# First attention: the values of each head half a round later, from the fourth round on

### What is the reference?

```
q, k, v = proj(wq), proj(wk), proj(wv)             # 16 heads of 64, 1024 tokens, width 128
scores  = where(causal, q @ k.T / 8, -inf)
out     = softmax(scores) @ v ;  y = out @ wo.T
x = layernorm(x + attention0(x)) ; x = layernorm(x + int8_linear(x))
x = layernorm(x + attention1(x)) ; x = layernorm(x + gated_ffn(x))
```

### What was edited?

In rounds from LATE on, the product of head 0 stands behind the small scores, where head 1's stood, and that of head 1 stands in the next round behind the big scores, where head 0's stood. The normalisation of a round's group moves from the end of that round to the end of the next. Before, this order held in rounds 28 to 31 only; now it holds in rounds 3 to 31. What follows round 31 is the same.

```diff
 ROUNDS = 4 * PAIRS
 LAG = 3
-LATE = ROUNDS - 4
+LATE = LAG
```

### What does the profiler show before the change?

One profiled execution on the slowest core, in us unless ns is written; L12 is line 12 of the kernel. 1 busy time (PEld: TensorE's weight loads), 2 busy tenths in 40 slices (PEclk: granted clock), 3 DMA queues, 4 the chain that ended last, 5 costly groups with the idle time before them and its releaser, 6 DMA issues.

```text
span 373.2 us, 10525 instructions; the slowest of 8 cores (365.7 to 373.2 us)
## 1 busy us (share of the span) xinstructions
PE 315.6 (85%) x3897; PEld 253.9 (68%) x3897; DVE 293.3 (79%) x773; ACT 282.6 (76%) x422; POOL 232.6 (62%) x205
## 2 busy tenths in 40 slices
PE   6798889798988799787887989977778999989994
PEld 5565667576766677665676879845556777788893
DVE  1988798878888689786897845889897889974872
ACT  2558889899998799986999843345779999972843
POOL 3067779696898779987599980110199998830000
PEclk9989899999999899998999999999999999999998
DMA  6355799999999979999999999002787999980000
GB/s 167 79 76 127 176 215 223 169 241 234 149 225 208 227 163 218 188 199 190 182 217 224 181 178 184 2 0 57 255 128 178 163 200 188 190 150 3 0 2 14
DMA packets 210034, 57.54 MB, mean 154 GB/s; under 512 B 199488, under 2 KB 208576, under 8 KB 209984
## 3 DMA queue, kind: packets, MB, share of 16 engines
q1 hardware_dynamic: 209456, 56.61, 82.1%
q10 hardware_dynamic: 528, 0.26, 0.3%
HBM read 7.97 MB, written 0.13 MB: 22 GB/s over the span
## 4 chain that ended last, share of the span: by engine, by line
PE 42%; DVE 20%; ACT 14%; DMA 13%; issue 7%; POOL 3%; DVEq 0%; POOLq 0%; ACTq 0%
DMA pT_job<-hl_job 11%; PE big L1025 8%; PE small L815 4%; POOL hl_job L768 3%; PE av L1032 3%; PE small L1025 3%; PE small L817 3%; PE small L816 3%; PE av L1033 2%; PE av L1034 2%; DVE q_lo L1316 2%; ACT p_job L1267 2%; DVE v_all L1359 2%; DVE probs L1428 2%; ACT hl_job L1265 2%
## 5 line engine op out<-in xcount | busy, mean ns | idle before, releaser
L768 POOL TENSOR_TENSOR hl_job<-p_job,hl_job 128x128 f16<-128x128 f32 (+7 forms) x128 | 160.5, 1289 | 35.8 <-DVE hl_job L1546 21.1
L1267 ACT ACTIVATE p_job<-p_job,neg_max 128x128 f32<-128x128 f32 (+7 forms) x128 | 92.0, 764 | 0.8 <-DVE neg_max L1415 0.8
L1415 DVE CUSTOM_DVE_ANT_0 p_job<-big,mask 128x1024 f32<-128x1024 f32 (+3 forms) x64 | 64.8, 1019 | 13.1 <-PE big L1025 10.3
L1032 PE MATMUL av<-v_all,pT_job 128*128 128x65 f16 x576 | 60.5, 194 | 10.3 <-DMA pT_job<-hl_job 9.6
L1032 PEld LDWEIGHTS av<-v_all,pT_job 128*128 128x128 f16 x576 | 53.2, 97 | 23.3 <-issue 21.0
L1265 ACT ACTIVATE hl_job<-p_job,neg_max 128x768 f16<-128x768 f32 (+3 forms) x60 | 58.7, 978 | 8.7 <-DVE neg_max L1415 6.5
L1033 PE MATMUL av<-v_all,pT_job 128*128 128x64 f16 x576 | 60.3, 195 | 0.0
L1034 PE MATMUL av<-v_all,pT_job 128*128 128x65 f16 x576 | 60.0, 194 | 0.0
L1034 PEld LDWEIGHTS av<-v_all,pT_job 128*128 128x128 f16 x576 | 53.8, 100 | 0.0
L1033 PEld LDWEIGHTS av<-v_all,pT_job 128*128 128x128 f16 x576 | 53.6, 98 | 0.1
L789 POOL TENSOR_TENSOR hl_two<-probs,hl_two 128x1024 f16<-128x1024 f32 (+1 forms) x28 | 46.3, 1660 | 3.5 <-ACT probs L1276 2.0
(11 more groups left out here) (354 smaller groups left out, 860.4 us busy)
## 6 DMA issues: line engine op xcount, KB each, us to landing
h_nat<-in_L_ffn_h_w SPq DMA_DIRECT2D x2, 1024.0 KB, 8.7
w_qk<-in_L_attn_Wqkv_w SPq DMA_DIRECT2D x3, 512.0 KB, 7.8
pT_job<-hl_job SPq DMA_TRANSPOSE x64, 5.3
w_nat<-in_L_ffn_w_w SPq DMA_DIRECT2D x3, 256.0 KB, 4.3
w_vo<-in_L_attn_wv SPq DMA_DIRECT2D x1, 512.0 KB, 7.5
w_vo<-in_L_attn_wo SPq DMA_DIRECT2D x1, 512.0 KB, 5.0
w_vo<-in_L_attn_Wo_w SPq DMA_DIRECT2D x1, 512.0 KB, 4.3
pT_two<-hl_two SPq DMA_TRANSPOSE x28, 4.2
```

What stands on the lines that cost most here:

```text
L768: nc.gpsimd.tensor_tensor(hl_of(n, e)[:, WIDTH + columns.start:WIDTH + columns.stop], p_of(n, e)[:, columns], hl_of(n, e)[:, columns], ALU ...
L1032: mm(out, ph, v[:, 0:D + 1], start=start, stop=False)
L1267: nc.scalar.activation(place, place, ACT.Exp, scale=-1.0, bias=bias).then_inc(exp_done, 1)
L1415: nc.vector.tensor_tensor_reduce(out=p_of(n, e)[:, columns], in0=(big, small)[size][e][:, 0:keys], in1=mask[:, S - keys:S], scale=-SCALE, ...
```

### How fast was the old version?

| | us |
|---|---|
| median of 3 runs (lowest to highest) | 372.73 (371.86 to 373.39) |
| the profiled execution, its own time | 374.97 |
| its span on the slowest core (core 6); all cores | 373.2; 365.7 to 373.2 |
| busy in the span: TensorE (matmul), VectorE, ScalarE, GpSimd | 315.6, 293.3, 282.6, 232.6 |
| share of the chain that ended last: PE, DVE, ACT, DMA | 42%, 20%, 14%, 13% |
| of it, the transposing DMA `pT_job<-hl_job` | 11% |
| that DMA, issue to landing, median of 64 | 5.3 |

### What was predicted before the run?

No engine was taken as clearly the limit in the first attention; engines wait briefly for one another. Of TensorE's 9.6 us of transfer waits, 4.2 us were taken as gain, giving 368.5 us, range 363.5 to 373.5.

### What happened to the run time?

Run time went down by 0.9%.

| | before | after |
|---|---|---|
| median, us (lowest to highest, 20 runs each) | 372.02 (370.03 to 383.04) | 369.35 (365.78 to 389.63) |
| ratio, 95% interval | 1 | 0.991 (0.9883 to 0.9937) |
| the profiled execution, its own time | 374.97 | 370.77 |
| its span on the slowest core | 373.2 (core 6) | 368.9 (core 1) |
| its mean span over the eight cores | 368.5 | 364.6 |

The change makes the kernel 0.9% faster, 3.3 us of 372.0. All ratios here leave disturbed runs out, so they need not be the quotient of the medians beside them.

A forecast was written before the change was run, and what follows sets the result against it.

The forecast's parts named there:

- TensorE's waits for the transfers: First attention, before value products: 9.6 us in 11 cases, longest 2.1 us; all should go, since products ask 3 us later.
- The normalisation, half a round later: End of a round: VectorE's 4.6 us wait for the product should go, as that product ended half a round before.
- somewhat under half of the 9.6 us: Share of TensorE's transfer waits in the first attention taken as gain: 4.2 us, to 368.5 us.
- The reasons given for taking less than half: First attention: VectorE and ScalarE have 3.6 and 1.6 us of 30 left; two transposes take 6.2 us of a 6.0 us round.
- The way to no gain or a loss: Removed wait becomes waits for scores and GpSimd, normalisation delays a score step: 374.5 us; chances within 0.5% 0.23, slower 0.15.
- `pT_job`, whose slot for head 1 is given back half a round later: Buffer claimed not to bind: its next transfer is issued only after GpSimd's last subtraction, later in that round.

### Why was the prediction right?

The change moves each head's value product, from the fourth round on, half a round later in TensorE's stream, and the normalisation with it. Forecast: 368.5 us, range 363.5 to 373.5. Measured: 369.35 us, ratio 0.991 (0.9883 to 0.9937), 3.3 us faster.

The main cause: before the change, value products came up before their transposed probabilities had landed. TensorE stood 7.6 us (mean of the cores) waiting; after, 0.6 us. Three kernels tie the time to this. With the waits of before put back into the changed kernel, and all else of it kept, TensorE waited 7.7 us again and the ratio to the kernel before was 1.000 (0.9956 to 1.0044), where the change had 0.9948 on the same chip. With the wait taken away in the old order, by letting each product read data of a round earlier (of the wrong query tiles, the same work), it was 0.996 (0.9927 to 0.9994) beside 0.9936 for the change: 1.6 of the change's 2.5 us of mean span over the cores; the other 0.9 us stay open. With half a round less slack than before, by making each product wait for the next transfer too, it was 1.0566 (1.0529 to 1.0602). One point stands against: a first measurement of the changed kernel with the old waits had kept the gain by its ratio, 0.9879, from four runs, though its mean span was only 0.7 us below the kernel before.

Point by point:

- TensorE's waits for the transfers: "All are shorter than the half round gained, so they should go." This was right: the longest was 2.1 us on the slowest core and 2.6 us over all cores, and the half round is 3 us. The slowest core's 9.6 us became 1.4 us.
- The normalisation, half a round later: "VectorE should go straight on to the next big scores." VectorE's wait for the product fell from 3.0 to 1.3 us on the mean core, but that was worth nothing by itself. With the normalisation alone moved, its wait fell to 1.1 us and the ratio was 1.0028 (0.9985 to 1.0071). The wait had come from late products: with the products reading data of a round earlier and the normalisation left in its old place, it fell to 1.2 us as well.
- The size, "somewhat under half of the 9.6 us": 4.2 us were forecast and 3.3 measured; the term was 0.9 us too large. The slowest core was taken as measure: the mean core had only 7.6 us to gain. The share itself was judged, not worked out, and one of its two reasons rested on a misreading, so that it came out near is in part luck.
- The reasons given for taking less than half: VectorE and ScalarE have little idle time, and the transposes follow one another too closely. The second rested on a misreading. Five transposes in 15.54 us had been read as 3.1 us of service each, two of them more than a round. But the queue spent most of its time waiting for GpSimd to finish the next tile, on the slowest core of the kernel before:

```profile
SPq L674 <- POOL hl_job L768: 139.5, 61, 6.7
```

So a row of several transfers spans the waiting between them, and its length tells how often they were asked for. Rows of the change, three in 8.61 and three in 10.32 us, are no faster, yet the rounds are shorter.
- What took back part of the time was the next step of the loop: TensorE's waits for VectorE at the small scores (low halves of keys and queries, values, negation) rose from 15.8 to 22.1 us, means over the cores between 36 and 215 us. They follow the removed wait: 20.5 and 20.7 us in the old order with products reading data of a round earlier, 17.5 and 18.0 in the changed kernel with the old waits put back.
- The way to no gain or a loss, that the removed wait turns into "waits for scores and for GpSimd", read as 10.3 and 21.1 us: the 21.1 us had been misread, as they are GpSimd's own waits for VectorE. Neither grew. On the mean core VectorE's waits for the big scores fell from 8.4 to 6.1 us, and GpSimd's for VectorE from 23.2 to 19.4. The wait that grew, TensorE's for VectorE, was not the one named. That the normalisation would delay another step did not show at the end of a round either.
- That `pT_job`, whose slot for head 1 is given back half a round later, does not bind held: no wait of the SP queue for a product appears in the trace of the change.

The Trainium skill, "DMA: Bandwidth & Descriptors", section "Rules for kernel authors", says to issue a DMA early and wait on its semaphore late, so that its fixed cost overlaps with compute. The trace agrees: the transfers landed a median of 5.3 us after their issue before the change and 5.4 us after it (slowest cores), and what changed is the place of the wait.

### What carries over to other kernels?

In a loop of in-order engines, look for the consumer whose wait is ended by a transfer, compare its longest wait with the distance that a later place would give, and move the consumer if a buffer allows it. Read the wait on the mean core and not on the slowest, and do not count on all of it: here 7.0 us of waiting went and 2.5 to 3.3 us of time came back, as the next dependency took the rest. Test such a reason by putting the old waits into the new order, with the change itself measured beside it. Tightening the old order shows whether the slack matters at all: here half a round the wrong way had an effect many times larger than the gain, far above the noise. By itself it does not say where the gain came from.

### What did the runs show of the hardware?

Slack is strongly asymmetric here. Half a round more, the change, brought 2.5 us of mean span. Half a round less, the old order with each value product waiting for the next transfer too, cost 20.7 (387.3 against 366.6 on the same chip), more than the 12.5 us by which TensorE's wait for the transfers grew (from 7.6 to 20.1). Part of the excess goes with TensorE's clock: over 45 to 220 us, core 2 had a granted clock of 1.00 in the kernel before (profiled on another chip) and 0.93 in this tightened one, so at most 0.07 of 175 us, about 12 us at full speed, were lost to the clock on that core (an estimate). How much of it reached the end was not separated. Windows of the tightened kernel:

```profile
core 2: us, PE busy (x) PEld busy (x) DVE busy (x) ACT busy (x) POOL busy (x), PEclk, DMA share, GB/s
...
145.00:150.00 5.00, 4.26 (x74) 3.41 (x75) 4.32 (x14) 4.79 (x8) 3.57 (x5) 1.00 0.91 204
150.00:155.00 5.00, 2.28 (x39) 1.49 (x37) 4.09 (x11) 4.67 (x9) 5.00 (x6) 0.98 1.10 161
155.00:160.00 5.00, 4.91 (x66) 4.13 (x67) 1.53 (x3) 0.96 (x2) 2.69 (x2) 0.67 1.17 267
...
165.00:170.00 5.00, 2.43 (x48) 2.02 (x47) 3.37 (x10) 4.91 (x8) 5.00 (x5) 0.85 1.23 192
170.00:175.00 5.00, 5.00 (x35) 3.89 (x33) 1.57 (x4) 1.09 (x4) 3.48 (x2) 0.50 1.07 238
```

Behind the two rows in which TensorE was busy least, 2.28 and 2.43 us of 5, the mean clock is 0.67 and 0.50; 0.50 is the lower of its two levels, 1.2 GHz. Part of the wait is thus paid a second time, in the work that follows it. The Trainium skill, "TensorE: Matmul & The Clock Gate", section "What's actually happening", says that an idle engine falls to 1.2 GHz. The rows agree in so far as the fall follows stretches in which TensorE was idle for more than half of the time.

The transposing transfer landed a median of 4.3 us after its issue on core 2 of the tightened kernel, against 5.4 us on core 2 of the kernel before. In the tightened kernel the transfers were issued further apart (3.3 against 3.0 us on average on that core), which fits; whether the distance alone makes them quicker was not tested.
